# Row maxima of causal attention scores in query tiles of 68 and 128 in place of 98 and 98, and the order of two VectorE steps, in a fused ViT layer

**Profiler page.** One profiled execution on the slowest core, in us unless ns is written; L12 is line 12 of the kernel. 1 busy time (PEld: TensorE's weight loads), 2 busy tenths in 40 slices (PEclk: granted clock), 3 DMA queues, 4 the chain that ended last, 5 costly groups with the idle time before them and its releaser, 6 DMA issues.

```text
span 1794.3 us, 48133 instructions
## 1 busy us (share of the span) xinstructions
PE 1625.1 (91%) x15648; PEld 1471.3 (82%) x15648; DVE 1473.4 (82%) x3174; ACT 1016.9 (57%) x2109; POOL 599.6 (33%) x647
## 2 busy tenths in 40 slices
PE   6667999999999999999999999999999999999874
PEld 6656888888888888888888888888888888888764
DVE  4556888889988888899888888998888889988843
ACT  0243666556656665566566655665666556656441
POOL 1132343334323433343234333432343334322220
PEclk9878999999999999999999999999999999999887
DMA  5234345444444454444444545444345444443411
GB/s 204 95 100 133 106 145 152 146 144 126 125 139 112 139 149 145 143 129 123 140 111 138 150 146 148 126 121 141 103 144 150 146 143 126 126 118 104 118 34 36
DMA packets 130894, 229.79 MB, mean 128 GB/s; under 512 B 34878, under 2 KB 113312, under 8 KB 119840
## 3 DMA queue, kind: packets, MB, share of 16 engines
q1 hardware_dynamic: 130848, 229.18, 43.1%
HBM read 149.22 MB, written 65.03 MB: 119 GB/s over the span
## 4 chain that ended last, share of the span: by engine, by line
PE 49%; issue 15%; DVE 13%; DMA 9%; ACT 5%; POOL 3%; SPq 2%; DVEq 1%; ACTq 0%; POOLq 0%
PE dense L542 11%; PE dense L756 6%; DMA g<-shares 5%; PE value_bank L706 3%; DVE g_hi L1193 3%; DVE g_lo L1196 3%; PE score L638 2%; PE dense L725 2%; PE score L605 2%; PE far L725 2%; PE far L638 2%; PE score L634 2%; SPq L419 2%; PE far L670 2%; DMA shares<-sums 2%
## 5 line engine op out<-in xcount | busy, mean ns | idle before, releaser
L1315 POOL TENSOR_SCALAR_AFFINE_SELECT e_far<-e_far 128x512 f32<-128x512 f32 x256 | 169.0, 660 | 524.1 <-ACT e_far L936 524.0
L936 ACT ACTIVATE e_far<-far 128x392 f32<-128x392 f32 x352 | 166.3, 501 | 123.1 <-PE far L670 123.0
L1307 POOL TENSOR_TENSOR x_lo<-x_raw,x_hi 128x1176 fp32r<-128x1176 f32 x62 | 165.8, 2695 | 203.1 <-ACT x_hi L871 203.1
L1112 DVE TENSOR_REDUCE negmax<-score 98x2 f32<-98x392 f32 (+1 forms) x384 | 199.0, 551 | 18.6 <-PE score L638 18.6
L1300 POOL TENSOR_TENSOR rstd<-shifted,minus_half 98x4 f32<-98x4 f32 x64 | 75.0, 1172 | 416.6 <-DVE shifted L1064 416.6
L1112 DVE TENSOR_REDUCE negmax<-far 98x2 f32<-98x392 f32 (+1 forms) x384 | 203.2, 556 | 5.7 <-PE far L638 0.4
L1321 POOL TENSOR_SCALAR_AFFINE_SELECT e_near<-e_near 68x272 f32<-68x272 f32 x256 | 201.1, 785 | 0.0
L756 PE MATMUL dense<-g_hi,sign 128*128 128x392 f32 x512 | 195.0, 381 | 0.2
L542 PE MATMUL dense<-x_hi,tok_hi 128*128 128x392 f32 x384 | 141.0, 367 | 42.6 <-DVE h L1202 32.8
L756 PE MATMUL dense<-g_lo,sign 128*128 128x392 f32 x512 | 173.6, 339 | 0.0
L946 ACT ACTIVATE xn<-dense,b,alpha 128x392 f32<-128x392 f32 x64 | 43.4, 678 | 186.4 <-PE dense L756 186.4
(11 more groups left out here) (173 smaller groups left out, 4962.7 us busy)
## 6 DMA issues: line engine op xcount, KB each, us to landing
x_raw<-x_in SPq DMA_DIRECT2D x32, 1176.0 KB, 6.0
parts_kept<-part SPq DMA_DIRECT2D x192, 196.0 KB, 2.9
q_stack<-parts_kept SPq DMA_DIRECT2D x192, 196.0 KB, 3.6
k_stack<-parts_kept SPq DMA_DIRECT2D x192, 196.0 KB, 3.4
h_kept<-h_new SPq DMA_DIRECT2D x32, 392.0 KB
g<-o_sums SPq DMA_DIRECT2D x256, 49.0 KB, 2.2
g<-shares SPq DMA_DIRECT2D x128, 98.0 KB
h_now<-h_kept SPq DMA_DIRECT2D x32, 392.0 KB
```

What stands on the lines that cost most here:

```text
L936: act.activation(e_far[:, i % E_SLOTS, 2 * pair:2 * pair + 2, :].rearrange("k h q -> k (h q)"), far_banks[(2 * i + pair) % 3][:, 0:2 * T], ...
L1112: dve.tensor_reduce(negmax[:, heads, 2 * image + qt], max_banks[f % 4][0:Q, 0:count * keys].rearrange("q (h k) -> q h k", h=count), AX.X, ...
L1307: pool.tensor_tensor(x_lo[:, at, :], x_raw[:, at, :], seen(x_hi[:, at, :]), ALU.subtract).then_inc(x_lo_done.sem, 1)
L1315: pool.affine_select(out=tile, in_=tile, compare_op=ALU.is_ge, fill=0.0, base=0, pattern=[[0, 4], [1, P]], channel_multiplier=-1).then_inc ...
```

**Old kernel.**

| | before |
|---|---|
| median of 3 runs | 1788.89 us |
| profiled execution, its own time | 1796.01 us |
| its span | 1794.3 us |
| granted TensorE clock | 0.973 of full speed |
| TensorE matmuls busy | 1625.1 us (91%) |
| VectorE busy | 1473.4 us (82%) |
| ScalarE busy | 1016.9 us (57%) |
| GpSimd busy | 599.6 us (33%) |

**Computes.**

```python
def attn(x):                      # x: (64 images, T = 196 tokens, D = 256), after a layer norm
    q_lat, k_lat, v_lat = ...     # 16 heads
    q = concat(q_c, rope(q_e)); k = concat(k_c, rope(k_e)); v = ...     # 16 per head
    scores = einsum('bhqd,bhkd->bhqk', q, k) / 4
    scores = where(causal, scores, -inf)
    y = einsum('bhqk,bhkd->bhqd', softmax(scores), v)
    return y @ Wc

h = patches(x) @ W                # 768 -> 256
h = h + attn(layernorm(h))
out = h + ffn(layernorm(h))       # 256 -> 1024 -> 256, weights binarised, exact gelu
```

**Change tried.** Each image's queries are parted at 68 instead of at 98. The fills of four heads then have 68 queries and 68 keys (272 columns), those of two heads have 128 queries and 196 keys (392 columns), and their mask matmul writes 2 x 128 columns instead of 2 x 98. The numbers of fills stay. The transposed maxima have 32 rows of 196 instead of 64 rows of 98, from two transposes, and so have the guard's tiles. The mask is built on GpSimd at the start instead of being loaded. `finish` comes ahead of `divide` in VectorE's program.

```diff
+LOW = 68
+HIGH = T - LOW
...
+            pool.memset(mask[:, :, :], 0.0).then_inc(mask_made, 1)
+            pool.wait_ge(mask_made, 1)
+            pool.affine_select(out=mask[:, :, :], in_=mask[:, :, :], compare_op=ALU.is_ge, fill=MASKED, base=0,
+                               pattern=[[0, 4], [-1, P]], channel_multiplier=1).then_inc(mask_made, 1)
...
-    negmax = sb("negmax", [Q, HEADS, TILES])
-    guard = sb("guard", [HEADS * TILES, GUARD, Q], BF16)
-    guard_rest = sb("guard_rest", [HEADS * TILES, Q])
+    negmax = sb("negmax", [P, 2, HEADS, PER])
+    guard = sb("guard", [HEADS * PER, GUARD, T], BF16)
+    guard_rest = sb("guard_rest", [HEADS * PER, T])
...
+            at, bank = image * T, max_banks[f % 4]
             if r < 4:
-                qt, heads = 0, range(4 * r, 4 * r + 4)
+                heads, start, queries, keys = range(4 * r, 4 * r + 4), 0, LOW, LOW
             else:
-                qt, heads = 1, range(2 * (r - 4), 2 * (r - 4) + 2)
...
+                heads, start, queries, keys = range(2 * (r - 4), 2 * (r - 4) + 2), LOW, HIGH, T
+            out = bank[0:queries, 0:len(heads) * keys].rearrange("q (h k) -> q h k", h=len(heads))
+            pe.matmul(out[:, :, start:keys], w["ident_bf"][0:queries, 0:queries], w["mask_bf"][0:queries, 0:len(heads), 0:queries],
                       start=True, stop=False, skip_group_check=True)
...
             for i, h in enumerate(heads):
-                mm = pe.matmul(bank[:, i * keys:(i + 1) * keys], q_stack[0:ROWS, h, at + qt * Q:at + (qt + 1) * Q],
+                mm = pe.matmul(out[:, i, :], q_stack[0:ROWS, h, at + start:at + start + queries],
                                k_stack[0:ROWS, h, at:at + keys], start=False, stop=(i == len(heads) - 1),
...
-            pe.transpose(value_bank[0:HEADS * TILES, 0:Q], negmax[:, :, :].rearrange("q h t -> q (h t)"),
-                         w["ident"][0:Q, 0:Q]).then_inc(max_turned.sem, 1)
+            pe.transpose(value_bank[0:HEADS * PER, 0:LOW], negmax[0:LOW, 0, :, :].rearrange("q h i -> q (h i)"),
+                         w["ident"][0:LOW, 0:LOW])
+            pe.transpose(value_bank[0:HEADS * PER, LOW:T], negmax[0:HIGH, 1, :, :].rearrange("q h i -> q (h i)"),
+                         w["ident"][0:HIGH, 0:HIGH]).then_inc(max_turned.sem, 1)
...
+            dve.tensor_reduce(negmax[0:queries, half, heads, image],
+                              max_banks[f % 4][0:queries, 0:count * keys].rearrange("q (h k) -> q h k", h=count),
                               AX.X, ALU.max, negate=True).then_inc(max_done.sem, 1)
...
+            if late:
+                finish(c - 2)
             if ffn:
                 divide(b)
-            if late:
-                finish(c - 2)
```

More of the change, by code:

```diff
@@ L79, in vit_layer @@
         ident = sb("ident", [P, P])
-        ident_bf, mask_bf = sb("ident_bf", [Q, Q], BF16), sb("mask_bf", [Q, 4 * Q], BF16)
+        ident_bf, mask_bf = sb("ident_bf", [P, P], BF16), sb("mask_bf", [P, 4, P], BF16)
         minus_half = sb("minus_half", [Q, TILES])
@@ L111, in prepare_weights @@
         ones = sb("ones", [P, 1])
-        mask = sb("mask", [Q, 4 * Q])
+        mask = sb("mask", [P, 4, P])
         folded = [ctx.enter_context(nc.psum_tensor(f"folded{i}", [P, 512], FP32)) for i in range(6)]
@@ L117, in prepare_weights @@
                  (wc, w["wc_in"]), (w["b1"], w["b1_in"]), (w["cos"], w["cos_in"]),
-                 (w["sin"], w["sin_in"]), (mask, w["mask_in"])]
+                 (w["sin"], w["sin_in"])]
         loads += [(w["b2"][:, k:k + 1], w["b2_in"][0:1, k * P:(k + 1) * P].rearrange("o p -> p o")) for k in range(KD)]
@@ L123, in prepare_weights @@
         hi_done, negative_done, sum_done, prep_done = sem("hi_done"), sem("negative_done"), sem("sum_done"), sem("prep_done")
-        ident_done = sem("ident_done")
+        ident_done, mask_made = sem("ident_done"), sem("mask_made")
         block = ctx.enter_context(nc.Block())
@@ L206, in _ @@
             dve.wait_ge(ident_done, 3)
-            dve.tensor_copy(w["ident_bf"][:, :], w["ident"][0:Q, 0:Q]).then_inc(prep_done, 1)
-            dve.tensor_copy(w["mask_bf"][:, :], mask[:, :]).then_inc(prep_done, 1)
+            dve.tensor_copy(w["ident_bf"][:, :], w["ident"][:, :]).then_inc(prep_done, 1)
+            dve.wait_ge(mask_made, 2)
+            dve.tensor_copy(w["mask_bf"][:, :, :], mask[:, :, :]).then_inc(prep_done, 1)
             dve.wait_ge(sum_done, 1)
@@ L626, in scores @@
                 pe.wait_ge(max_done.sem, max_done.count(c, f - 3))
+            at, bank = image * T, max_banks[f % 4]
             if r < 4:
-                qt, heads = 0, range(4 * r, 4 * r + 4)
+                heads, start, queries, keys = range(4 * r, 4 * r + 4), 0, LOW, LOW
             else:
-                qt, heads = 1, range(2 * (r - 4), 2 * (r - 4) + 2)
[L631 to L634, removed]
+                heads, start, queries, keys = range(2 * (r - 4), 2 * (r - 4) + 2), LOW, HIGH, T
+            out = bank[0:queries, 0:len(heads) * keys].rearrange("q (h k) -> q h k", h=len(heads))
+            pe.matmul(out[:, :, start:keys], w["ident_bf"][0:queries, 0:queries], w["mask_bf"][0:queries, 0:len(heads), 0:queries],
                       start=True, stop=False, skip_group_check=True)
-            at = image * T
             for i, h in enumerate(heads):
-                mm = pe.matmul(bank[:, i * keys:(i + 1) * keys], q_stack[0:ROWS, h, at + qt * Q:at + (qt + 1) * Q],
+                mm = pe.matmul(out[:, i, :], q_stack[0:ROWS, h, at + start:at + start + queries],
                                k_stack[0:ROWS, h, at:at + keys], start=False, stop=(i == len(heads) - 1),
@@ L1107, in row_max @@
             if r < 4:
-                qt, heads = 0, slice(4 * r, 4 * r + 4)
+                half, heads, queries, keys = 0, slice(4 * r, 4 * r + 4), LOW, LOW
             else:
-                qt, heads = 1, slice(2 * (r - 4), 2 * (r - 4) + 2)
-            count, keys = heads.stop - heads.start, Q * (qt + 1)
-            dve.tensor_reduce(negmax[:, heads, 2 * image + qt], max_banks[f % 4][0:Q, 0:count * keys].rearrange("q (h k) -> q h k", h=count),
+                half, heads, queries, keys = 1, slice(2 * (r - 4), 2 * (r - 4) + 2), HIGH, T
+            count = heads.stop - heads.start
+            dve.tensor_reduce(negmax[0:queries, half, heads, image],
+                              max_banks[f % 4][0:queries, 0:count * keys].rearrange("q (h k) -> q h k", h=count),
                               AX.X, ALU.max, negate=True).then_inc(max_done.sem, 1)
@@ L1118, in split_guard @@
                 dve.wait_ge(guard_loaded.sem, guard_loaded.all(c - 1))
-            src = value_bank[0:HEADS * TILES, 0:Q]
+            src = value_bank[0:HEADS * PER, 0:T]
             dve.tensor_copy(guard[:, 0, :], src).then_inc(guard_split.sem, 1)
```

**Effect.** New time over old: 0.9822, so faster.

The changed kernel takes 1755.84 us, the median of 4 runs (1755.65 to 1757.36), where the kernel before took 1789.04 us in the same comparison (4 runs, 1783.7 to 1790.24). The ratio is 0.9822 with a 95% interval of 0.9802 to 0.9842: faster by 33.2 us.

A forecast was written before the change was run, and what follows sets the result against it. TensorE and VectorE were taken to share the bound, so gains must come on both. Per chunk VectorE gains 1.3 us and TensorE 1.4, counted as 1.05 for 31 chunks, 32 us in all: 1757 us, between 1738 and 1776.

The forecast's parts named there:

- both mechanisms: Shorter VectorE reductions in the four-head fills, 1.0 us a chunk; `finish` ahead of `divide`, about 1.0 us TensorE, 0.65 us VectorE.
- The reductions: VectorE's maxima in the eight four-head fills a chunk lose 120 columns each: 0.12 us a fill, 1.0 us a chunk.
- the VectorE sum: VectorE's gain per chunk: 1.0 us from maxima, minus 0.35 for the guard, plus 0.65 from the order, 1.3 us.
- TensorE's columns: Four-head fills write 240 columns fewer, two-head fills 60 more in the mask: net 0.4 us a chunk less on TensorE.
- 30 more queries: On TensorE, more queries in a stationary tile should be hidden; no time was counted for them.
- The guard: VectorE's four guard splits get 98 columns more each, costing 0.3 to 0.4 us a chunk.
- The order: `finish` before `divide` fits the residual addition into VectorE's idle time: about 1.0 us TensorE, 0.65 us VectorE a chunk.
- the sum: Savings over a whole chunk: VectorE 1.3 us, TensorE 0.4 + 1.0 = 1.4 us, counted as 1.05 us for 31 chunks.
- ScalarE and GpSimd pace the exponentials: Between VectorE and TensorE these engines set the exponentials' pace; a reason to count 1.05 us a chunk, without its own size.
- The other side: VectorE waits in `finish`, starting `divide` and rotation 0.6 us later a chunk; maxima save nothing as TensorE paces fills: about 1800 us.

**Why the prediction was right.**

**The main cause.** The kernel is 33.2 us faster (0.9822, 0.9802 to 0.9842) mainly because VectorE's last residual addition (`finish`) no longer stands behind `divide`, which itself waited for a DMA. TensorE's token matmuls write the banks that `finish` releases; they waited for it, 32.8 us in 28 times, and that wait is gone. The new order alone gave 0.9804 (0.9774 to 0.9834), 1762.68 us against 1794.97. With a wait for the end of `divide` put ahead of the token matmuls in the changed kernel, it took 1811.17 us, where the kernel before took 1795.25 in the same comparison; that wait is longer than the one removed (2.18 us between the two matmul starts, 1.45 before).

**The time.** 1757 us was forecast, in a range of 1738 to 1776, and 1755.84 measured; per chunk 1.05 us were forecast and 1.07 read from the traces. The direction and both mechanisms were right. That the total came so close is partly luck: the gain from the reductions was put far too high and that from the order too low, and the two errors cancel.

**The reductions.** The prediction gave 0.12 us less for each four-head fill and 1.0 us a chunk. The duration is right, 557 to 427 ns. What arrives is not: the fill phase shortened by 0.27 us, and with the shorter reductions alone the kernel gained 11 us (0.9919, 0.9889 to 0.995), while VectorE's waits for fills rose from 19.0 to 38.6 us. This term was the largest of the VectorE sum and three to four times too large as a gain.

**TensorE's columns.** 0.4 us a chunk were forecast. With 68 columns a head in the four-head fills and nothing else changed, no gain could be seen (0.9998, 0.9975 to 1.002). TensorE has enough slack in the fills of the kernel before that its own columns do not count there, though not enough to keep up with much faster reductions. Whether they count once the reductions are short, no run shows. That the two-head fills' 30 more queries would be hidden is borne out by their scores: 250 ns each with 98 queries and with 128. Their wider masks show, though: the mask matmul of a two-head fill took 253 to 261 ns and takes 280 to 284, and VectorE's idle time ahead of the two-head reductions went from 2.4 to 16.5 us. That may be why the fill phase shortened by no more (0.27 us) than with the shorter reductions alone (0.34 us); no run has the narrow masks with the short fills.

**The guard.** Four splits of 196 columns instead of 98 were to cost 0.3 to 0.4 us of VectorE's time. They take 0.35, 0.35, 0.25 and 0.35 us instead of 0.25, 0.25, 0.20 and 0.25, which is 0.35 us in sum. With the old order that was mostly hidden in the wait for the shares. With the new one guard to first shuffle is 0.12 us longer than without the new tiles, and TensorE's waits for GpSimd are 5.5 us longer over the run, about 0.18 us a chunk; the tiles add only 0.12 us a chunk to the order's 0.95. Which of the two takes back more than half of the 0.28 us that the fills gained there, no run separates.

**The order.** The prediction had `finish` go into the time in which VectorE idled for the shares, and TensorE go straight on. The mechanism came as forecast on both engines, and its size was understated: 1.0 us for TensorE, of which a part was thought lost because VectorE's sum also had to shrink. It did not have to. Between the guard and `normalise` VectorE had 25.9 and 21.3 us of waits for the output projection over the run, so TensorE was the path there. One more addition of 555 ns a chunk on VectorE, behind `finish`, left the kernel before at 1.0012 (0.9995 to 1.0029). The 0.65 us of VectorE's idle time that the prediction put into its sum therefore counted for nothing by itself, except that it made room for `finish` at no cost. Nor is a wait's length in the trace all that it costs: in one chunk the shown 1.60 us was a distance of 1.94 us between two matmul starts that are otherwise 0.18 us apart, so 1.76 us. Over 24 chunks that distance had a median of 1.45 us, so 1.27 us were lost in a typical chunk.

**The step that was weak** is thus the sum: it added up each engine's savings over the whole chunk and took both as needed everywhere. The chunk before had stretches with different paths, VectorE with little slack on TensorE in the fills, TensorE from the guard to `normalise`, and each saving counts only in the stretch where its engine is the path. Done that way, as an estimate from the traces: 0.27 us in the fills and 1.27 us from the removed wait, less 0.52 us of longer waits of TensorE for GpSimd (16.2 us over 31 chunks), is 1.02 us, where 1.07 were measured. For the order alone it is 1.27 less 0.35, so 0.92 us, where 0.95 were measured.

**What was given back.** TensorE's waits for GpSimd's mask selects rose from 13.8 to 30.0 us, 0.5 us a chunk, which the prediction had only as "ScalarE and GpSimd pace the exponentials". With the order alone they were 24.5 us. This is read from the traces; no run took that wait away. There is a second reading that no run excludes. VectorE's waits for the output projection are gone after the change (14.9 us, of which 11.3 once, and 2.9 us), and its rotation of q and k takes longer (the last section has the numbers), so VectorE has hardly any slack left from the guard to `normalise` and may limit the gain too. The added operation that cost nothing was tried in the kernel before alone.

**The other side.** The prediction named as its strongest way of being wrong that VectorE, waiting in `finish` for TensorE's transposes, starts what follows 0.6 us later. The wait came, 0.4 us a chunk with the order alone, but what follows did not start later: guard to first shuffle went from 5.57 to 5.25 us, since `divide` no longer waits for its shares.

**What to carry to other kernels.**

Find the path stretch by stretch before adding up savings: a step that merely stands in front of the one another engine waits for can be worth more than all the shorter instructions. It shows as a wait whose releaser is the step behind it in the program (here `finish`, behind `divide`). When two engines hand buffers back and forth with little slack, expect a saving on one of them to arrive only in part, here a third, and test it by shortening each side alone. An operation that nothing reads, put where an engine seems to be idle or busy, tells cheaply whether that engine's time counts there.

**What the runs showed of the hardware.**

Instructions of VectorE and GpSimd took longer after the change, though their work there is the same. With the new order alone, which changes no instruction, VectorE's busy time rose from 1473.4 to 1490.2 us and GpSimd's from 599.6 to 616.5. VectorE's addition of the rotated halves, with both inputs in SBUF, took 975 ns on average before, 1491 ns with the new order alone and 1656 ns after; GpSimd's select on `e_far` took 660, 753 and 824 ns, while that on `e_near` fell from 785 to 751 and 719 ns. Rows of the kernel after, from VectorE's and GpSimd's timelines:

```profile
924.42 1.82 DVE L1156 TENSOR_TENSOR qk<-qk,turned 128x392 f32<-128x392 f32 x1
...
924.75 0.63 POOL L1323 TENSOR_SCALAR_AFFINE_SELECT e_far<-e_far 128x512 f32<-128x512 f32 x1
...
927.20 1.36 POOL L1323 TENSOR_SCALAR_AFFINE_SELECT e_far<-e_far 128x512 f32<-128x512 f32 x1
```

The same addition took 0.56 us in the kernel before at 945.80, where it had begun ahead of the chunk's first select; and a select like the last took 0.63 us in the row above it. The exponentials now begin earlier against VectorE's rotation of q and k (in the chunks shown the first matmul for them starts 0.60 us after the first shuffle, 1.79 before), so other instructions meet: VectorE's subtraction on 128x784 fell from 1533 to 1306 ns at the same time. From the kernel before to the kernel after VectorE's busy time rose by 2.6 us although its reductions fell from 402.2 to 374.9 us. The Trainium skill (SBUF — State Buffer, "SBUF: two separate sides") says that a VectorE operation with two SBUF inputs and a GpSimd operation that reads SBUF hold a shared port pair in turn, and that the later one waits for the whole of the other. The trace agrees in kind: the addition of 1.82 us begins 0.38 us after a select does and ends 0.49 us after the third select from there, as if it had waited for all three. No run took one of the two engines away.

The order also took the unsteadiness out of the chunks. Before, guard to first shuffle lay between 5.34 and 7.03 us, with `divide` waiting for its shares 31 times in the run; with the order alone it was 5.23 to 5.28 us in all 25 chunks, and `divide` waited twice in the run: elsewhere the shares have landed when `finish` is done.
